# An earlier finish for F1's chunks, wq's second product behind A2's first turn, and F2's squares added up by VectorE

## The chip, the cores and the metric

The kernel runs on all 8 cores of one Trainium2 chip. Each core takes two of the 16 batches and the whole set of weights; the cores don't talk to each other. The metric is the device time of the slowest core, in microseconds (us): 324.51 us as the median of 3 runs of the kernel before (324.3 to 339.58).

TensorE (PE) does matmuls and transposes, VectorE (DVE), ScalarE (ACT) and GpSimd (POOL) do the elementwise work, and SyncE (SP) issues every transfer from memory.

## The reference

Four layers, each an attention over a small context and a feed-forward part, both added to x, with a layer norm ahead of each. The parts that matter here are F1 (32 experts with a router, and a shared one), A2 (attention with keys and values of its own and query weights wq) and F2 (weights quantised to three values, an RMS norm of the hidden values):

```python
x = x + _L1_ffn_ref(_layernorm(x), router_w, router_bias, w_gate, w_up, w_down, sw_gate, sw_up, sw_down)   # F1
x = x + _L2_xattn_ref(_layernorm(x), ctx_512, Wq, Wkv_expand, Wout)                                         # A2
x = x + _L2_ffn_ref(_layernorm(x), w_gate_up, w_proj)                                                       # F2

def ternary_quant(w_fp32, g=64):          # of F2's weights, in groups of 64
    w = w_fp32.astype(bfloat16)
    w_g = w.reshape(-1, g)
    scale = clip(mean(abs(w_g), axis=-1, keepdims=True), 1e-08, None)
    q = clip(round(w_g / scale), -1, 1)
    ...
gu = einsum('bsd,hd->bsh', x, wq_gu)      # F2
gate, up = split(gu, 2, axis=-1)
h = silu(gate) * up
hn = h * rsqrt(mean(h * h, axis=-1) + eps)
return einsum('bsh,dh->bsd', hn, wq_p)
```

x is 16 x 128 x 256; the hidden width of F2 is 1024, so that the mean of its squares goes over eight blocks of 128.

## The kernel before

Everything of a core's 256 tokens stays on the chip; only weights come in. The stages run in this order: A0, wc, F0, A1, F1, wq, A2, wout, F2, A3, F3. An experts stage goes through its hidden units in blocks of 128, one block a step: `gate_up` (TensorE, 12 matmuls of 256 columns in F1, 8 in F2), silu (ScalarE), product of the two sides (VectorE, `mul`), and `down` two steps later (TensorE). In F1, 34 steps, each `down` goes to one of two banks, and VectorE adds it to X, weighed by the router, another step later (`add`); `down(i)` waits for `add(i - 2)`. The last two additions come behind the loop (L1187).

Weights come as fp32 and are split into a high part (ScalarE, `split_high`, L654) and a low part (GpSimd, `split_low`, L531); SP loads a block when GpSimd is done with the one four before it.

**The quantisation of F2's weights** is spread over the earlier stages, in 12 chunks of 512 columns: 0 to 2 in F0, 3 to 9 in F1, 10 and 11 in A2. A chunk has six pieces, which `QUANT_STEPS` puts into successive steps: Qa (ScalarE, absolute value, L708), Qg (ScalarE, sign, L711) and Qs (TensorE, group sums, L1328; VectorE, scale, L1038), Qd (VectorE L1042, L1045), Qr (VectorE L1048, L1051), Qo (VectorE, L1055, writes WQ). `QUANT_AT` says in which steps of F1 the chunks begin: 7, 11, 15, 19, 23, 26 and 29, so that the last one's Qo falls into step 33, the last. SP's loads of QA (L400) stand in its one queue behind the weights of the block that belongs to the chunk two before.

**wq and A2.** The second layer norm's result is turned (TensorE), copied (ScalarE, L687), its low part taken (VectorE, L907), and multiplied by wq, tile by tile: turn 0, product 0, turn 1, product 1. ScalarE does both copies and then a one-element exponential, which loads its table. VectorE does: low part 0, norm of tile 1, copy of product 0, queries of unit 0, low part 1, queries of unit 1, copy of product 1. Then A2 goes through a list of stages written by `order(2)`; the list is walked by every engine, and each does its part of a stage: T (queries turned), K (fillers, matmuls whose result nobody reads), F (scores for the maxima), R (queries turned again with the maxima), S (scores), P (values), O (output turned), and the pieces of chunks put in by `with_quant`. Fillers are issued by `keep_clock(n, ...)`, n matmuls of 512 columns (L1265).

**F2's squares.** ScalarE squares each hidden block (`hidden_high`, L790) into one of two buffers; TensorE multiplies it with a column of ones, 2 tiles a block, adding up over the blocks in PSUM (`squares`, L1515), and ScalarE's next square but one waits for that. VectorE turns the sums into the inverse root's argument (L1200), GpSimd takes the power (L637).

Of the kernel before, what the change touches and what calls it, by code (L numbers as in the profile page):

```python
# [21 lines left out]
P = 128  # L22
# [71 lines left out]
def with_quant(stages, chunks, start):  # L94
# [7 lines left out]
    for i, e in enumerate(stages):  # L102
        res.append(e)
        for j in range(n):
# [5 lines left out]

N_GU = KD * 2 * 8 * P
# [10 lines left out]
         "A2": with_quant(order(2), range(BEFORE_A2, N_TQ), 0), "A3": with_others(order(4), [("H", i, 0) for i in F3_EARLY], 8, 12)}  # L122
# [27 lines left out]
IDLE_LAST = 3  # L150
IDLE_TURN = {"wc": 2, "F0": 13, "F1": 9, "wq": 8, "wout": 2, "F2": 13, "F3": 9}
# [41 lines left out]
def weighed(f):  # L193
# [27 lines left out]
    "w0 w1 w2 w3 d0 d1 d2 d3 d4 d5 d6 d7 whi wlo gate gu sil mul wb ah al dn y ones sq ss ms rms acc half xhalf "  # L221
# [6 lines left out]
QUANT_AT = {F0: (range(3, 3 + 3 * TQ_F0, 3), 0), F1: ((7, 11, 15, 19, 23, 26, 29), TQ_F0 + TQ_A1)}  # L228
# [10 lines left out]
def build(nc, x, ctx, lw, bias_c, bias_r, bias_g, wb, qw, out):  # L239
    stack = ExitStack()  # L240
    with stack:
# [72 lines left out]
        SQ = sb("SQ", [P, 2, T])  # L314

# [333 lines left out]
        def _(act):  # L649
# [34 lines left out]
            def high(name):  # L684
                for t in range(NT):
                    act.wait_ge(S.ln_t, turn_at(name) + t + 1)
                    nc.scalar.copy(XT[:, 0, :, tokens(t)], turn_bank(name, t)[:, 0:D].rearrange("p (c q) -> p c q", c=KD)).then_inc(S.ln_hi, 1)  # L687
# [91 lines left out]
            def experts(f):  # L779
# [6 lines left out]
                def hidden_high(i):  # L786
                    n = f.step + i
                    act.wait_ge(S.mul, n + 1)
                    ge(act, S.ss, i - 1)
                    nc.scalar.activation(SQ[:, i % 2], AV[:, n % HELD], ACT.Square).then_inc(S.sq, 1)  # L790
                    ge(act, S.dn, n - 2)
                    nc.scalar.copy(AH[:, n % 3], AV[:, n % HELD]).then_inc(S.ah, 1)
# [46 lines left out]
            high("wq")  # L839
            first_exp(1)  # L840
            attention(ATT["A2"])
# [12 lines left out]
        def _(dve):  # L854
# [253 lines left out]
            def experts(f, to_stats=None):  # L1108
# [19 lines left out]

                def add(i):

                    n = f.step + i
                    dve.wait_ge(S.dn, n + 1)
                    ge(dve, S.y, i)
                    if i == 2:
                        dve.wait_ge(S.wgt, f.route + 1)
                    for t in range(NT):
                        got = B[4 + n % 2][:, bass.ts(t, D)]
                        if i < 2:
                            last = nc.vector.tensor_tensor(X[:, t], got, X[:, t], ALU.add)
                        else:  # L1140
                            last = nc.vector.scalar_tensor_tensor(out=X[:, t], in0=got, scalar=WGT[:, t, i - 2:i - 1],  # L1141
                                                                  in1=X[:, t], op0=ALU.mult, op1=ALU.add)
                    last.then_inc(S.y, 1)
# [10 lines left out]
                for i in range(f.n):  # L1154
# [10 lines left out]
                    if f is F2 and i >= 1:  # L1165
                        low(i - 1)
                    if f is F1:
# [29 lines left out]
                if f is F2:  # L1197
                    dve.wait_ge(S.ss, f.n)
# [57 lines left out]
        def _(pe):  # L1256
# [73 lines left out]
            def attention(a):  # L1330
# [52 lines left out]
                for stage, n, s in ORDER[a.name]:  # L1383
# [16 lines left out]
                    elif stage == "Qs":  # L1400
                        quant(n, turned("Qs", n))
                    elif stage == "K":
# [31 lines left out]
            def experts(name):  # L1434
# [76 lines left out]
                def squares(i):  # L1511

                    pe.wait_ge(S.sq, i + 1)
                    for t in range(NT):
                        last = nc.tensor.matmul(B[4 + t][:, 0:2], SQ[:, i % 2, tokens(t)], ONES[:], start=i == 0, stop=i == f.n - 1)  # L1515
                    last.then_inc(S.ss, 1)

                def last_downs():

                    for t in range(NT):  # L1520
                        for i in range(f.n - 1 - LAG, f.n):
                            n = f.step + i
                            if f is F2:
                                if t == 0:
                                    squares(i)
# [19 lines left out]
                for i in range(f.n + behind):  # L1545
# [11 lines left out]
                    elif i >= behind:  # L1557
                        squares(i - behind)
                        down(i - behind)
# [33 lines left out]
            for t in range(NT):  # L1593
                turn("wq", t)
                product("wq", t)
# [77 lines left out]
```

## Time and profile before

| what | value |
|---|---|
| median of 3 runs | 324.51 us (324.3 to 339.58) |
| the profiled execution | 325.9 us |
| its span, core 4, the slowest | 324.1 us (321.3 to 324.1) |
| TensorE busy | 301.5 us, 93% |
| VectorE busy | 204.3 us, 63% |
| ScalarE busy | 161.0 us, 50% |
| GpSimd busy | 134.6 us, 42% |
| chain: TensorE, VectorE, ScalarE, issue, DMA | 73%, 9%, 6%, 5%, 3% |

Times in the rows are us from the span's start on core 4 unless another core is named. In a timeline row the first number is the start, the second the time busy, then the engine, the line, the operation and what it writes and reads; in square brackets stands the engine's idle time before it and what ended it. A row can merge several instructions (x4). In the chain of waits each piece has its start, its length and what it is. F1 runs from about 111 to 194 us, wq to 202, A2 to 227, F2 from 235 to 250.

### The profile page before, as it was taken

To read this page: it belongs to the slowest core of one execution; us is meant where nothing else is said; L and a number is where in the kernel's file an instruction comes from. 1 tells how busy PE (TensorE), PEld (TensorE's weight loads), DVE (VectorE), ACT (ScalarE), POOL (GpSimd) and SP (SyncE) were. 2 spreads that over 40 slices of the span, in tenths; PEclk is the share of its full clock that TensorE was granted. 3 is DMA by queue.
4 is the path that set the end of the run, shared out by engine and by line. 5 is a ranking of instruction groups with operands and counts; after the bars stand their busy time and mean duration, and the time that the engine had idled before them with its cause. 6 is when DMAs were issued, how large, how long until landed. Compare 5 with 4: busy or idle time off the path is not lost.

```text
span 324.1 us, 6284 instructions; the slowest of 8 cores (321.3 to 324.1 us)
## 1 busy us (share of the span) xinstructions
PE 301.5 (93%) x2140; PEld 249.5 (77%) x2140; DVE 204.3 (63%) x528; ACT 161.0 (50%) x339; POOL 134.6 (42%) x219
## 2 busy tenths in 40 slices
PE   6798999899999999999999985989999989999996
PEld 4657989785556898999999974867799655589895
DVE  5636656798754463988899986464654875453233
ACT  3695454752774335456655422366256277533310
POOL 4095998791131044977665651031102131103510
PEclk9999799999999799999999998799999999999999
DMA  6571466964120025588777780000000022003200
GB/s 145 179 162 52 117 130 170 228 139 114 48 79 4 3 71 141 141 212 197 184 183 193 207 216 17 0 2 0 2 1 3 0 71 60 2 0 97 68 0 32
DMA packets 21038, 29.76 MB, mean 92 GB/s; under 512 B 2832, under 2 KB 11408, under 8 KB 20880
## 3 DMA queue, kind: packets, MB, share of 16 engines
q1 hardware_dynamic: 21008, 29.37, 35.3%
q8 instruction: 17, 0.28, 0.4%
q14 instruction: 13, 0.11, 0.1%
HBM read 29.10 MB, written 0.26 MB: 91 GB/s over the span
## 4 chain that ended last, share of the span: by engine, by line
PE 73%; DVE 9%; ACT 6%; issue 5%; DMA 3%; POOL 2%; SPq 0%; DVEq 0%; ACTq 0%; POOLq 0%
PE B L1465 16%; PE B L1506 8%; PE B L1467 8%; PE B L1265 5%; PE B L1377 4%; PE B L1508 4%; PE B L1362 4%; PE B L1353 4%; PE B L1340 3%; PE B L1462 2%; PE B L1410 2%; DMA QA<-qw 2%; DVE QX L1073 2%; PE B L1535 1%; DMA X<-x 1%
## 5 line engine op out<-in xcount | busy, mean ns | idle before, releaser
L531 POOL TENSOR_TENSOR WL<-WS,WH 128x256 fp32r<-128x256 f32 x124 | 89.6, 747 | 86.0 <-ACT WH L654 85.7
L1465 PE MATMUL B<-XT,WH 128*128 128x256 f32 x496 | 111.5, 305 | 0.0
L1465 PEld LDWEIGHTS B<-XT,WH 128*128 128x128 f32 x496 | 84.1, 195 | 2.1 <-issue 0.4
L1467 PE MATMUL B<-XT,WL 128*128 128x256 f32 x248 | 65.8, 287 | 0.0
L784 ACT ACTIVATE SIL<-B 128x256 f32<-128x256 f32 x70 | 27.0, 385 | 75.8 <-PE B L1465 73.0
L1114 DVE TENSOR_TENSOR AV<-B,SIL 128x256 f32<-128x256 f32 x70 | 29.4, 421 | 39.4 <-PE B L1465 33.6
L1467 PEld LDWEIGHTS B<-XT,WL 128*128 128x128 f32 x248 | 48.5, 195 | 1.1
L1073 DVE TENSOR_REDUCE QX<-B 128x4 fp32r<-128x512 f32 x48 | 31.6, 688 | 18.4 <-PE B L1353 17.7
L654 ACT CAST WH<-WS 128x512 fp32r<-128x512 f32 x62 | 37.7, 616 | 0.3 <-DMA WS<-wb 0.3
L1506 PE MATMUL B<-WD,AV 128*128 128x256 f32 x136 | 35.0, 379 | 1.2 <-DVE X L1141 1.2
L734 ACT ACTIVATE EX<-B 128x512 f32<-128x512 f32 x48 | 29.1, 607 | 13.9 <-PE B L1362 8.4
L1265 PE MATMUL B<-KS_A,IDENTR 128*128 128x512 f32 (+1 forms) x124 | 34.3, 398 | 0.0
L467 POOL TENSOR_TENSOR RS<-VE,HALF 128x1 f32<-128x1 f32 x16 | 9.1, 566 | 52.0 <-DVE VE L870 52.0
L1506 PEld LDWEIGHTS B<-WD,AV 128*128 128x128 f32 x136 | 23.3, 189 | 3.8 <-issue 1.0
L1141 DVE SCALAR_TENSOR_TENSOR X<-B,WGT,X 128x256 f32<-128x256 f32 x60 | 26.0, 474 | 0.0
L1265 PEld LDWEIGHTS B<-KS_A,IDENTR 128*128 128x128 f32 x124 | 21.5, 193 | 3.6 <-issue 0.8
L1340 PE MATMUL B<-IDENT,QX 128*128 128x128 f32 x128 | 20.2, 284 | 2.8 <-ACT KS_A L666 1.4
L1508 PE MATMUL B<-WD,AV 128*128 128x256 f32 x88 | 21.9, 379 | 0.0
L1377 PE MATMUL B<-EX,VU_A 128*32 128x128 f32 x384 | 20.4, 285 | 0.7 <-ACT EX L734 0.7
L1362 PE MATMUL B<-QXT,KS_A 128*128 128x512 f32 x40 | 19.7, 492 | 1.0 <-ACT QXT L730 1.0
L1340 PEld LDWEIGHTS B<-IDENT,QX 128*128 128x128 f32 x128 | 15.6, 145 | 6.3 <-DVE QX L1073 2.0
L1353 PE MATMUL B<-KS_A,QXT 128*128 128x512 f32 (+1 forms) x48 | 16.6, 399 | 1.6 <-ACT QXT L723 0.6
(195 smaller groups left out, 464.0 us busy)
## 6 DMA issues: line engine op xcount, KB each, us to landing
WS<-wb SPq DMA_DIRECT2D x62, 256.0 KB, 3.4
WD<-wb SPq DMA_DIRECT2D x62, 128.0 KB, 3.4
QA<-qw SPq DMA_DIRECT2D x12, 256.0 KB, 4.4
LWRAW<-lw SPq DMA_DIRECT2D x1, 1072.0 KB, 10.1
X<-x SPq DMA_DIRECT2D x2, 128.0 KB, 3.0
out<-X SPq DMA_DIRECT2D x2, 128.0 KB, 1.8
BC<-bias_c SPq DMA_DIRECT2D x1, 128.0 KB, 9.9
CTX<-ctx SPq DMA_DIRECT2D x1, 64.0 KB, 2.7
```

The source lines that it names most:

```text
L531: last = nc.gpsimd.tensor_tensor(WL[:, idx % RING, cols], WS[:, idx % RAW, cols], WH[:, idx % RING, cols].bitcast(F32), ALU.subtract)
L654: nc.scalar.copy(WH[:, idx % RING], WS[:, idx % RAW]).then_inc(S.whi, 1)
L1073: nc.vector.tensor_reduce(maxima, of_step, AX, ALU.max).then_inc(S.mx, 1)
L1265: nc.tensor.matmul(bank[:, 0:of.shape[1]], by, of, start=True, stop=True)
L1340: last = nc.tensor.transpose(bank[:, tokens(j)], QX[:, n, tokens(j)].bitcast(F32), IDENT[:])
L1353: last = nc.tensor.matmul(B[s % 2][:, bass.ts(i, w)], QXT1[:, n % 2, tokens(j)], keys, start=not a.own_kv, stop=True, skip_group_check=a.o ...
L1362: last = nc.tensor.matmul(B[2 + s % 2][:], KS1[a.keys][:, n, tokens(s)], QXT2[:, n % 2], start=True, stop=True)
L1377: last = nc.tensor.matmul(B[6 + n % 2][bass.ts(j, STRIP), tokens(s)], values_of, EX[:, (q0 + s) % 4, tokens(j)], start=True, stop=True, sk ...
L1465: last = nc.tensor.matmul(bank[:, 0:T], WH[:, k, at], x, start=first, stop=final)
L1467: nc.tensor.matmul(bank[:, 0:T], WL[:, k, at], x, start=False, stop=False)
L1506: last = nc.tensor.matmul(B[4 + n % 2][:, bass.ts(t, D)], hidden, WD[:, idx % RING], start=True, stop=True)
L1508: last = nc.tensor.matmul(B[6 + t][:, 0:D], hidden, WD[:, idx % RING], start=i == 0, stop=i == f.n - 1)
```

## The change

F1's seven chunks begin at steps 7, 11, 14, 17, 20, 23 and 26; SP's loads of QA move with them. In the wq stage the second product becomes a stage "W" of A2's list, behind the first T; four fillers stand between the first turn and its product and four behind the second turn; ScalarE's table load is done between its two copies. In F2 TensorE's squares are done once, in the end: VectorE adds up the squares of blocks 0 to 6 in SQ_SUM, and TensorE multiplies that and the last block's with ones.

```diff
+def with_second_product(stages):
+    return [("T", 0, 0), ("W", 0, 0)] + stages[1:]

-         "A2": with_quant(order(2), range(BEFORE_A2, N_TQ), 0), ...
+         "A2": with_quant(with_second_product(order(2)), range(BEFORE_A2, N_TQ), 0), ...
+IDLE_WQ = 4
-QUANT_AT = {F0: (range(3, 3 + 3 * TQ_F0, 3), 0), F1: ((7, 11, 15, 19, 23, 26, 29), TQ_F0 + TQ_A1)}
+QUANT_AT = {F0: (range(3, 3 + 3 * TQ_F0, 3), 0), F1: ((7, 11, 14, 17, 20, 23, 26), TQ_F0 + TQ_A1)}
+        SQ_SUM = sb("SQ_SUM", [P, T])

 ScalarE
-            def high(name):
-                for t in range(NT):
+            def high(name, *tiles):
+                for t in tiles or range(NT):
...
                     act.wait_ge(S.mul, n + 1)
-                    ge(act, S.ss, i - 1)
-                    nc.scalar.activation(SQ[:, i % 2], AV[:, n % HELD], ACT.Square).then_inc(S.sq, 1)
+                    ge(act, S.sg, i - 2)
+                    nc.scalar.activation(SQ_SUM[:] if i == 0 else SQ[:, i % 2], AV[:, n % HELD], ACT.Square).then_inc(S.sq, 1)
...
-            high("wq")
+            high("wq", 0)
             first_exp(1)
+            high("wq", 1)
             attention(ATT["A2"])

 VectorE
+                def gather(i):
+                    dve.wait_ge(S.sq, i + 1)
+                    ge(dve, S.sg, i - 1)
+                    nc.vector.tensor_tensor(SQ_SUM[:], SQ[:, i % 2], SQ_SUM[:], ALU.add).then_inc(S.sg, 1)
...
                     if f is F2 and i >= 1:
                         low(i - 1)
+                    if f is F2 and i >= 2:
+                        gather(i - 1)
...
-                    dve.wait_ge(S.ss, f.n)
+                    dve.wait_ge(S.ss, 1)

 TensorE
+                    elif stage == "W":
+                        product("wq", 1)
...
-                def squares(i):
-                    pe.wait_ge(S.sq, i + 1)
+                def squares():
+                    pe.wait_ge(S.sg, f.n - 2)
                     for t in range(NT):
-                        last = nc.tensor.matmul(B[4 + t][:, 0:2], SQ[:, i % 2, tokens(t)], ONES[:], start=i == 0, stop=i == f.n - 1)
+                        nc.tensor.matmul(B[4 + t][:, 0:2], SQ_SUM[:, tokens(t)], ONES[:], start=True, stop=False)
+                    pe.wait_ge(S.sq, f.n)
+                    for t in range(NT):
+                        last = nc.tensor.matmul(B[4 + t][:, 0:2], SQ[:, (f.n - 1) % 2, tokens(t)], ONES[:], start=False, stop=True)
                     last.then_inc(S.ss, 1)
...
                                 if t == 0:
-                                    squares(i)
+                                    if i == f.n - 1:
+                                        squares()
                                     pe.wait_ge(S.al, i + 1)
...
                     elif i >= behind:
-                        squares(i - behind)
                         down(i - behind)
...
-            for t in range(NT):
-                turn("wq", t)
-                product("wq", t)
+            turn("wq", 0)
+            keep_clock(IDLE_WQ, B[6], IDENTR[:], KS1["A1"][:, 0])
+            product("wq", 0)
+            turn("wq", 1)
+            keep_clock(IDLE_WQ, B[6], IDENTR[:], KS1["A1"][:, 0])
             pe.wait_ge(S.mask, 4)
             attention(ATT["A2"])
```

`with_quant` places chunk pieces by position in the list. With the list one stage longer, the pieces Qs of chunk 10 and Qa and Qg of chunk 11 stand ahead of scores S 0 0, where they stood behind it; the other pieces keep their neighbours.

## Rows read from the trace of the kernel before

**Rows 1.** The page's part 2: granted clock in 40 slices of the span, in tenths.
```profile
PEclk9999799999999799999999998799999999999999
```
**Rows 2.** The view of the cores: span and mean granted clock.
```profile
core 1: 322.6 us, clock 0.984
core 4: 324.1 us, clock 0.979
```
**Rows 3.** F1 by stretches, VectorE alone: stretch, length, busy (instructions), clock, DMA, GB/s.
```profile
146.80:156.60 9.80, 8.68 (x18) 1.00 0.80 187
166.40:173.50 7.10, 6.30 (x14) 1.00 0.80 205
173.50:180.60 7.10, 6.96 (x16) 1.00 0.79 197
```
**Rows 4.** Timeline of F1's end.
```profile
190.39 0.87 DVE L1141 SCALAR_TENSOR_TENSOR X<-B,WGT,X 128x256 f32<-128x256 f32 x2
191.17 1.04 DVE L1055 TENSOR_TENSOR WQ<-QM,QG 128x512 fp32r<-128x512 bf16 x1
...
192.13 0.87 DVE L1141 SCALAR_TENSOR_TENSOR X<-B,WGT,X 128x256 f32<-128x256 f32 x2
...
193.15 1.10 PE L1506 MATMUL B<-WD,AV 128*128 128x256 f32 x4 [0.64 <-DVE X L1141]
```
**Rows 5.** Timeline of VectorE in F1: the same piece at two places.
```profile
147.94 1.20 DVE L1055 TENSOR_TENSOR WQ<-QM,QG 128x512 fp32r<-128x512 bf16 x1
...
177.60 0.68 DVE L1055 TENSOR_TENSOR WQ<-QM,QG 128x512 fp32r<-128x512 bf16 x1
```
**Rows 6.** Timelines of ScalarE and SP, and the tile QA from 100 to 200 us.
```profile
136.63 0.63 ACT L708 ACTIVATE QU<-QA 128x512 bf16<-128x512 f32 x1
...
146.64 0.43 SPq L400 DMA_DIRECT2D QA<-qw  x1
...
DMA to landing us min/median/max: 4.1/4.4/4.8
```
**Rows 7.** Stretches, busy PE, PEld, DVE, ACT, POOL, clock: twice core 4, then core 1.
```profile
196.20:199.00 2.80, 0.99 (x7) 0.79 (x8) 2.25 (x7) 0.37 (x1) 0.68 (x2) 1.00 0.00 0
204.00:207.90 3.90, 3.47 (x13) 2.75 (x12) 1.81 (x4) 1.95 (x6) 0.00 (x0) 0.61 0.00 0
204.00:207.90 3.90, 3.46 (x21) 2.83 (x21) 2.13 (x5) 2.10 (x6) 0.00 (x0) 0.94 0.00 0
```
**Rows 8.** Timeline of the wq stage.
```profile
200.03 1.28 ACT L678 ACT_TABLE_LOAD   x1
200.21 0.29 DVE L1029 TENSOR_TENSOR QX<-AO,QX 128x128 fp32r<-128x128 f32 x1
...
200.99 0.55 PE L1258 MATMUL B<-LW,XT 128*128 128x256 f32 x1 [1.38 <-DVE XT L907]
```
**Rows 9.** Chain of waits: fillers and turns in A2 and in A3.
```profile
203.46 1.28 PE B L1265 x3
...
206.44 0.80 PE B L1340 x4
...
254.39 0.70 PE B L1265 x3
```
**Rows 10.** Timeline of A2, around the first exponential.
```profile
210.69 0.60 ACT L734 ACTIVATE EX<-B 128x512 f32<-128x512 f32 x1 [0.98 <-PE B L1366]
...
211.76 0.63 PE L1340 MATMUL B<-IDENT,QX 128*128 128x128 f32 x4 [0.44 <-DVE QS L1038]
...
212.85 0.50 PE L1349 MATMUL B<-MQ,IDENTR 128*128 128x512 f32 x1 [0.47 <-ACT QXT L723]
```
**Rows 11.** F2: two rows of the chain, one of the timeline, one of the chain.
```profile
242.71 0.34 PE B L1515 x4
...
244.56 0.34 PE B L1515 x4
...
247.60 0.43 DVE L1127 TENSOR_TENSOR AL<-AV,AH 128x256 fp32r<-128x256 f32 x1 [0.71 <-ACT AH L792]
...
250.22 3.73 PE B L1265 x16
```

More of the change, by code:

```diff
@@ L121 @@
          "A1": with_others(with_quant(order(4), range(TQ_F0, TQ_F0 + TQ_A1), 4), [("H", i, 0) for i in F1_EARLY], 18, 12),
-         "A2": with_quant(order(2), range(BEFORE_A2, N_TQ), 0), "A3": with_others(order(4), [("H", i, 0) for i in F3_EARLY], 8, 12)}
+         "A2": with_quant(with_second_product(order(2)), range(BEFORE_A2, N_TQ), 0), "A3": with_others(order(4), [("H", i, 0) for i in F3_EARLY], 8, 12)}
 TURNED = {a: [e[:2] for e in ORDER[a] if e[0] in ("T", "R", "O", "Qs")] for a in ORDER}
@@ L220 @@
     "axn qh qhi qlo tq q1 f mx rq q2 st ex pv ot tb rd on o qpad "
-    "w0 w1 w2 w3 d0 d1 d2 d3 d4 d5 d6 d7 whi wlo gate gu sil mul wb ah al dn y ones sq ss ms rms acc half xhalf "
+    "w0 w1 w2 w3 d0 d1 d2 d3 d4 d5 d6 d7 whi wlo gate gu sil mul wb ah al dn y ones sq sg ss ms rms acc half xhalf "
     "ld_q0 ld_q1 group q_a q_g q_sum q_s q_d q_m q_r q_k q_out"
```

## The prediction

> **What bounds the kernel now.** I read the page's clock line first [rows 1]: the granted clock is at 9 tenths or more except in one slice near 36 us, one near 108 us and two at 202 to 218 us. The cores differ by what those cost: the slowest is core 4, and core 1, which has the same three dips, is 1.5 us shorter [rows 2]. Core 4's chain of waits has TensorE in most of its pieces, so work taken off TensorE in a stretch that it fills is worth its whole length, and work on another engine only where TensorE is seen to stand for it. Of the three places that the change touches, I then read the timeline and the chain.
>
> F1's end: TensorE's next to last product of F1 had to wait for VectorE [rows 4]. VectorE's last piece of the last chunk (WQ, 1.04 us) stands between two additions to X, and the last product starts at 193.15, 0.64 us of idleness before it, when the addition of 192.13 is done.
>
> The wq stage: TensorE is busy for 0.99 of 2.80 us, and from about 201 to past 207 it runs at 1.2 GHz on core 4; core 1 is back at 2.4 GHz for most of the last stretch [rows 7]. The queries of A2's first unit are ready at 200.21 + 0.29 = 200.50, but TensorE has wq's second product in front of them, waits 1.38 us for its operand, and ends it near 202.60 [rows 8].
>
> F2: each block pays 0.34 us for four matmuls of the squares, once in 1.85 us (244.56 - 242.71), with TensorE filled [rows 11].
>
> **Part 1, the chunks of F1.** The last pieces move from steps 31 to 33 to steps 28 to 30. At the end nothing then stands between the two additions: the second starts one addition's issue behind the first, near 191.1 instead of 192.13, and ends near 192.0 instead of 193.0. The last product starts once the product ahead of it is through (0.86 us of array time after 191.40, so 192.26): **0.9 us** gained, bounds 0 (it waits for something else) and 0.95.
>
> What pays for it is VectorE in steps 11 to 28. No chunk work is added, but it has three steps for a chunk where it had four. At the wide spacing it is busy for 6.30 of 7.10 us in one stretch; at the narrow one, which the kernel already has from step 23 on, 6.96 of 7.10 [rows 3]: full, but TensorE's steps in that stretch are no longer than elsewhere. In the stretch that becomes denser GpSimd also has the own keys to do, and VectorE's 9.80 us hold 8.68 us of work for one four-step cycle. Less one step's own 0.42 + 0.87 = 1.29 less the overlap of about 0.15, that is 7.5 us of work for 7.1 us: some 0.4 us of lag a chunk, for three chunks, 1.2 us. Before TensorE feels it, the addition of a step may be about 1 us late (it ends some 1.2 us into a 2.29 us step). I take 0, bounds 0 and -1.2 us.
>
> Here a rule speaks against the change. The rows: the same WQ piece took 1.20 us beside GpSimd's work and 0.68 us elsewhere [rows 5]. The Trainium skill, SBUF — State Buffer, "Who interferes with whom", says that a VectorE instruction with two SBUF inputs contends with a GpSimd instruction that reads SBUF, and that the later one is blocked for the whole of the other. By that rule a chunk's five such instructions could each stand behind one 0.7 us GpSimd subtraction; this is taken up as a rival below. By it the sum of this part could be -2 us instead of +0.9.
>
> The loads: each chunk's QA comes from an issue about 10.0 us after the chunk two before it was read (146.64 - 136.63), and lands in 4.1 to 4.8 us [rows 6], 14.1 to 14.8 us together. Two chunks are six steps of 2.29 us plus two group products of 0.22, 14.2 us, so a load may come up to 0.6 us late. ScalarE's copy of QA is last in its step, with 0.87 us idle behind it, and TensorE uses the result a step later: 0. SP's order does not change otherwise; the two loads moved past two or three weight loads wait for signs of ScalarE that are long given.
>
> **Part 2, wq and A2's start.** Everything here is told on the clock of before (0.9 us later than it will be). TensorE now does the first turn of A2 right behind four fillers (0.94 us) at 200.6. ScalarE: the table load (1.28 us [rows 8]) starts behind the first copy at 197.9 and is over with its one activation near 199.4, before the second tile's turn is there at 199.6, so it is hidden; ScalarE's part of the queries then comes near 200.3 instead of 201.7. Were it late, it would cost at most the 0.3 us by which it overlaps. The order after that: turn 0, product (its operand is ready at about 200.9), three fillers, both maxima stages, turn 1. At half clock three fillers take 1.28 us and a turn 0.80 us; at full clock 0.70 us and, by the same ratio of 0.55, 0.44 us [rows 9]. The product takes 6 x 0.12 = 0.72 us, the two stages 0.94 us (1.70 at half clock, from 204.74 to 206.44).
> At full clock turn 1 ends at 200.62 + 0.44 + 0.72 + 0.70 + 0.94 + 0.44 = 203.86. Before, 206.44 + 0.80 = 207.24. That is **3.4 us** on core 4. Does the clock stay up? The eight fillers go into the two gaps (1.0 and 1.4 us) in which TensorE stood, so that it is busy for some 4.2 of the 4.9 us before the turn instead of 1.6; in the neighbouring stages with fillers like that the records show full clock. I take it that it stays. On cores whose half clock was short, like core 1, the same step gives about 2.1 us.
>
> **Part 3, the last chunk's place in A2.** By the order's own arithmetic the added stage moves the last chunk's Qs, Qa and Qg ahead of scores 0 (before: behind). ScalarE was idle for 0.98 us ahead of the first exponential, and then made TensorE wait with the two chunk activations in front of the copy for turn 2 [rows 10]. Now they fill the idle time. But TensorE's other turn still waits for VectorE's QS (211.76), so it goes on at about 212.2 instead of 212.85: **0.6 us**, bounds -0.3 (the exponential comes 0.2 us later) and 0.65.
>
> **Part 4, F2's squares.** Five sets of squares go from the running blocks, and of the three in the end two are left (the sum, and the last block's): 6 x 0.34 = 2.05 us less. VectorE adds six sums at the price of the subtraction of the same size, 0.43 us; its block is then 0.42 + 0.43 + 0.43 = 1.28 us against a TensorE block of 1.86 - 0.34 = 1.52 us, and it had 0.71 us idle before each subtraction [rows 11]. ScalarE's block is three activations of about 0.4 us; its wait for TensorE goes. In the end the sixth sum is there about 0.05 to 0.1 us after TensorE asks. So **1.95 us**, bounds 0.4 (VectorE sets the pace) and 2.05. The 16 fillers that follow (3.73 us) start as much earlier, and the queries behind them do too (251.1 against fillers ending at 252.0): nothing comes in between.
> The Trainium skill, TensorE: Matmul & The Clock Gate, "Wait — 56ns, not 53.3ns?", has starts of small matmuls no closer than about 25 ns; at that price the six sets would be worth 0.6 us. The chain has 85 ns for each of these, with a weight load in front, and the row decides.
>
> **The sum.** 0.9 + 3.4 + 0.6 + 1.95 = 6.85 us. The profiled execution took 325.9 us with a span of 324.1, 1.8 us around it: 325.9 - 6.85 = 319.05. The median of the runs is 324.51, 1.4 us less than the profiled run; core 1's span with the 1.8 us gives 324.4, and with the short half clock the sum is 0.9 + 2.1 + 0.6 + 1.95 = 5.55, so 324.5 - 5.55 = 318.95. Both ways **319.0 us**.
>
> **The rivals.**
> 1. *The clock falls all the same* in the wq stage. For: the last F1 steps also have idle time, and the place where a core loses its clock differs by several us between cores. Against: the busy share. Then turn 1 ends at 200.62 + 0.85 + 1.28 + 1.28 + 1.70 + 0.80 = 206.5, 0.7 us better, not 3.4: 325.9 - 4.15 = 321.7. This is also the case in which the fillers don't do what they are put there for. Chance 0.14.
> 2. *VectorE becomes the bound in F1*, moderately: the 1.2 us of lag reach TensorE or grow a little: 320 to 321. Chance 0.09.
> 3. *VectorE becomes the bound in F2*: the blocks stay at 1.85 us because each sum comes between a subtraction and the next product; 1.55 us less gained, 320.6. Against: 0.24 us of slack by the rows. Chance 0.07.
> 4. *Slower than before*: GpSimd's subtractions block VectorE in every dense chunk. Place: steps 11 to 30, one mechanism, the shared read port. It decides from (6.85 + 1.0) / 5 = 1.6 us of lag in each of the five chunk intervals that become or stay narrow. If each of five instructions stood 0.5 us longer (1.20 against 0.68), that is 2.6 us a chunk, 13 us less the 1 us of room and what the idle steps take up, about 5 us net lost: 330. Against: the dense stretch of before already has one GpSimd pair in every step and kept pace. Chance 0.04.
> 5. *More than forecast*: the half clock also costs the slowest core less elsewhere, or the chunk order saves its full 1 us: 317. Chance 0.04.
>
> **How the numbers follow.** The forecast has 0.62, with a range of its own of 317.4 to 320.6. 8 in 10 is 316.9 to 322.2: rivals 1 to 3 lie in it mostly. Less than 318.0 is faster by over 2% (about what a measurement of this kernel can tell from no change): about 0.19 of the forecast's chance and rival 5's 0.04, 0.23. Slower by over 2%, over 331.0, is the upper part of rival 4, 0.03. The rest, 0.74, is within 2%.
>
> **What would show it.** Granted clock 1.00 from F1's end to A2's end, and a turn of A2 directly behind fillers; no piece of WQ between F1's last two additions; no idle time of TensorE ahead of F1's last product; F2's blocks 1.5 us apart; VectorE full in steps 11 to 28, with F1's steps still 2.29 us apart. It would be wrong if the clock line kept its dip near 205 us, if F1's products waited for additions in its middle, or if F2's blocks waited for VectorE.

## The result, and the profile after

The changed kernel took 319.35 us (median of 5 runs, 317.63 to 319.7), the kernel before 324.51: a ratio of 0.9834, with a 95% interval of 0.9813 to 0.9855. That is 5.2 us less, and 0.35 us from the 319.0 forecast. In some executions the cores of one die run at a lower clock and take longer (here 339.58 and 352.63 us for the kernel before); the ratios, here and below, leave such executions out, so that a ratio isn't quite the quotient of two medians. The profiled execution took 317.63 us and was the quickest of the five; what its sisters' 1.7 to 2.1 us more may be is taken up below.

The page's clock line after the change (granted clock in tenths, 40 slices; it answers to [rows 1]):

```profile
PEclk9999999999999799999999999999999999999999
```

The dip near 205 us is gone. The one at the fourteenth slice, near 107 us, is F1's start, with which the change has nothing to do. Core 3 has it and core 0 has not, as the view of the cores shows (span, mean granted clock):

```profile
core 0: 313.2 us, clock 1.000
...
core 3: 315.9 us, clock 0.995
...
core 7: 315.0 us, clock 1.000
```

The fall itself costs 1.5 of the 2.7 us between them (F1's two lengths in the table below). The rest lies ahead of F1: F0, from its first to its last gate/up product, took 34.82 us on core 0 and 36.10 to 36.13 on five others, two of them with a mean clock of 1.000 (cores 4 and 7). F0 differs so between the cores of nearly every profile here; what makes it was not tried.

Timeline of core 3 at F1's end (start, length, engine, line, operation; in brackets the idle time before it and what ended it):

```profile
189.39 1.85 DVE L1154 SCALAR_TENSOR_TENSOR X<-B,WGT,X 128x256 f32<-128x256 f32 x4
...
190.40 2.08 PE L1523 MATMUL B<-WD,AV 128*128 128x256 f32 x8 [0.53 <-DVE X L1154]
```

The two additions to X stand as one group of four, no WQ between them, and TensorE's last two down products run as one group of eight. The 0.64 us of idleness ahead of the last one [rows 4] is gone; ahead of the one before it TensorE still stands for 0.53 us (0.58 before).

The same core in the wq stage, with the table load between the copies and fillers ahead of A2's first turn:

```profile
195.42 1.18 PE L1280 MATMUL B<-KS_A,IDENTR 128*128 128x512 f32 x4
...
196.10 1.28 ACT L685 ACT_TABLE_LOAD   x1
...
197.60 1.19 PE L1280 MATMUL B<-KS_A,IDENTR 128*128 128x512 f32 x4
...
198.46 0.29 DVE L1037 TENSOR_TENSOR QX<-AO,QX 128x128 fp32r<-128x128 f32 x1
...
199.01 0.63 PE L1355 MATMUL B<-IDENT,QX 128*128 128x128 f32 x4 [0.22 <-DVE QX L1037]
...
199.39 0.36 PE L1273 MATMUL B<-LW,XT 128*128 128x256 f32 x1
```

A2's first turn (L1355) comes ahead of wq's second product (L1273 and on), and nothing waits 1.38 us as in [rows 8]. In the chain of waits of this core (start, length, engine, tile, line) the fillers and the turns are those of full clock, 0.69 and 0.45 us where [rows 9] have 1.28 and 0.80; then F2, its blocks and its end:

```profile
200.35 0.69 PE B L1280 x3
...
201.97 0.45 PE B L1355 x4
...
233.83 0.94 PE B L1479 x8
...
235.25 0.94 PE B L1479 x8
...
239.28 0.40 ACT AH L799
239.70 0.44 DVE AL L1135
240.68 0.43 PE B L1532 x4
241.12 0.45 PE B L1535 x4
```

A block is 235.25 - 233.83 = 1.42 us where it was 1.85 [rows 11]. At the end TensorE waits for the last block's two halves (AH on ScalarE, AL on VectorE), and two sets of squares (L1532, L1535) are left.

**Stage lengths.** A total cannot tell 0.8 us from noise, so here and in every experiment I took from the trace of each core the starts of the first weight loads of the stages, and their differences. Between cores that kept their clock they agree within 0.15 us, F3's within 0.3, which is what makes terms of a few tenths readable.

| from ... to (us) | before | after | gained |
|---|---|---|---|
| F1's first to its last gate/up product | 80.43 or 81.92 | 80.44 or 81.93 | 0 |
| that one to F1's last down product | 3.55 | 2.74 | 0.81 |
| that one to A2's first turn | 9.12 to 9.24 | 7.62 | 1.5 |
| A2's first turn to its last value product | 21.84 to 23.22 | 20.88 to 20.92 | 1.0 to 2.3 |
| F2's first product to A3's first turn | 18.64 to 18.77 | 16.76 to 16.79 | 1.98 |
| F3's first product to the end | 37.94 to 38.26 | 37.58 to 37.86 | 0.3 |

F1's two values are without and with the fall of the clock near 107 us: before 3 and 5 cores, after 6 and 2. So such a fall costs 1.5 us. The way from A2's last value product to F2 (9.32 us) and from A3's first turn to F3 (32.4) didn't change.

### The profile page after: what moved, and what is told of

Same layout as the page of the kernel before. It is cut to its first block, busy times and chain, and to the rows that moved or that the text cites. A ratio compares the mean times of both kernels' runs of the same rounds, so it can differ in the third digit from the quotient of the medians.

```text
span 315.9 us, 6262 instructions; the slowest of 8 cores (313.2 to 315.9 us)
## 1 busy us (share of the span) xinstructions
PE 297.3 (94%) x2124; PEld 244.8 (77%) x2124; DVE 205.8 (65%) x534; ACT 160.2 (51%) x339; POOL 134.5 (43%) x219
## 4 chain that ended last, share of the span: by engine, by line
PE 74%; DVE 8%; ACT 6%; issue 5%; DMA 3%; POOL 2%; SPq 0%; DVEq 0%; ACTq 0%; POOLq 0%
PE B L1482 16%; PE B L1523 9%; PE B L1484 8%; PE B L1280 6%; PE B L1525 5%; PE B L1392 4%; PE B L1377 4%; PE B L1368 4%; PE B L1355 3%; PE B L1427 2%; PE B L1479 2%; DVE QX L1081 2%; DMA WS<-wb 2%; PE B L1556 1%; POOL LW L545 1%
## 5 line engine op out<-in xcount | busy, mean ns | idle before, releaser
L1482 PE MATMUL B<-XT,WH 128*128 128x256 f32 x496 | 110.2, 302 | 0.0
L1482 PEld LDWEIGHTS B<-XT,WH 128*128 128x128 f32 x496 | 82.9, 192 | 2.3 <-issue 0.4
L1484 PE MATMUL B<-XT,WL 128*128 128x256 f32 x248 | 65.1, 284 | 0.0
L1122 DVE TENSOR_TENSOR AV<-B,SIL 128x256 f32<-128x256 f32 x70 | 29.5, 422 | 37.6 <-PE B L1482 30.1
L1081 DVE TENSOR_REDUCE QX<-B 128x4 fp32r<-128x512 f32 x48 | 31.5, 688 | 15.1 <-PE B L1368 14.4
L1280 PE MATMUL B<-KS_A,IDENTR 128*128 128x512 f32 (+1 forms) x132 | 35.8, 392 | 0.0
L1280 PEld LDWEIGHTS B<-KS_A,IDENTR 128*128 128x128 f32 x132 | 22.4, 189 | 3.8 <-issue 0.8
L1355 PE MATMUL B<-IDENT,QX 128*128 128x128 f32 x128 | 19.5, 276 | 1.8 <-DVE QS L1046 0.6
L1355 PEld LDWEIGHTS B<-IDENT,QX 128*128 128x128 f32 x128 | 14.8, 140 | 6.0 <-issue 2.1
```

Of the source, the lines that this page charges most:

```text
L1081: nc.vector.tensor_reduce(maxima, of_step, AX, ALU.max).then_inc(S.mx, 1)
L1122: nc.vector.tensor_tensor(AV[:, n % HELD], B[2 + n % 2][:, 0:T], SIL[:, n % 3], ALU.mult).then_inc(S.mul, 1)
L1280: nc.tensor.matmul(bank[:, 0:of.shape[1]], by, of, start=True, stop=True)
L1355: last = nc.tensor.transpose(bank[:, tokens(j)], QX[:, n, tokens(j)].bitcast(F32), IDENT[:])
L1482: last = nc.tensor.matmul(bank[:, 0:T], WH[:, k, at], x, start=first, stop=final)
L1484: nc.tensor.matmul(bank[:, 0:T], WL[:, k, at], x, start=False, stop=False)
```

## The experiments

Theory A was that the edits act each at its place by the terms of the sum, and that the fillers of the wq stage are what keeps TensorE's clock. Theory B was that the clock there depends on something else (the order, or chance), or that other terms carry the gain. The ratios are to the kernel before on the same chip, with 95% intervals. The kernel before was profiled only with the changed kernel's first run, so the stage lengths are compared with that profile.

**1. The chunk places alone.** Only this of the change is kept:

```
-QUANT_AT = {... F1: ((7, 11, 15, 19, 23, 26, 29), ...)}
+QUANT_AT = {... F1: ((7, 11, 14, 17, 20, 23, 26), ...)}
```

> The kernel before with the seven earlier chunks alone. My theory: 0.8 to 0.9 us less, all of it between F1's last gate and up product and its last down product (3.55 us from the one to the other before, 2.75 after); F1's 34 steps stay at 80.4 us from the first to the last product, because VectorE keeps pace. Rival (VectorE or GpSimd falls behind in the dense steps): F1's steps take 81 us or more and the total is 0 to 2 us worse. The time: 323.6 us, ratio 0.997.

326.27 us, ratio 1.0009 [0.9988, 1.0029]. F1's end is 2.74 to 2.78 us on all eight cores, the full 0.8 us. The total doesn't show it: 0.997 was expected, and the interval leaves out a gain of 0.8 us. In the profiled execution F1 took 81.6 to 86.0 us, since cores ran at a granted 0.81 once or twice in it, for 3.5 to 15 us at a time. A stretch of core 0 (stretch, length, then busy time and instructions of TensorE, its weight loads, VectorE, ScalarE and GpSimd, granted clock, DMA share, GB/s):

```profile
176.00:181.00 5.00, 5.00 (x33) 4.72 (x32) 4.28 (x11) 1.78 (x4) 2.60 (x4) 0.81 0.72 185
```

TensorE is full there, so idleness didn't bring this down. The earlier chunks aren't what lengthens F1: for each us at 0.81 (and without the falls of 1.5 us) it took 0.13 to 0.14 us more here, and as much in experiments 2 and 3, where the chunks are at their old places. Experiments 1 to 4 share this disturbance, and the kernel before took 326.30 us beside them and 324.4 beside the later ones; it wasn't profiled there. So for experiments 1 to 4 the stages decide, and why experiment 1's total shows nothing of its 0.8 us is not settled.

**2. The wq order with its fillers alone** (F1's and F2's edits undone).

> The kernel before with the wq part alone (second product behind A2's first turn, table load between the copies, four fillers twice, chunk pieces moved by one place). My theory: the largest part, 2.4 to 3.8 us less by core between F1's last down product and A2's last value product (31.1 to 32.4 us before, 28.5 after), and the granted clock at 1.0 from 195 to 225 us on every core. Rival (the clock needs F1's earlier end too, since F1's last steps leave TensorE idle twice): a core still falls to 1.2 GHz, and the gain is about 1 us on it. The time: 321.6 us, ratio 0.991.

324.09 us, ratio 0.9921 [0.9887, 0.9955]. From the last down product to A2's first turn 7.62 to 7.83 us, A2 20.88 to 20.93 us, and no fall of the clock in the stage on any core. So this edit carries its 2.5 to 3.8 us by itself. F3's start, untouched, lost its clock on one core (core 5; 39.47 us from F3's first product to the end). This core in the wq stage:

```profile
200.00:206.00 6.00, 5.34 (x34) 4.32 (x33) 3.84 (x11) 3.47 (x10) 0.00 (x0) 1.00 0.01 3
```

**3. F2's squares alone** (the other two edits undone).

> The kernel before with F2's squares added up by VectorE alone. My theory: 1.95 to 2.0 us less, all in F2 (18.76 us from its first product to A3's first turn before, 16.8 after). Rival (part of F2's gain came from an earlier or later start, or is given back in A3): less than 1.5 us in F2, or A3 longer by more than 0.2 us. The time: 322.5 us, ratio 0.994.

325.84 us, ratio 0.9986 [0.9957, 1.0014]; 0.994 was expected. F2 to A3 took 16.67 to 16.79 us, 2.0 us gained as expected. But 1.15 us of it went again in a place that none of the theories named: on all eight cores the clock fell at F3's start, and F3 took 39.06 to 39.28 us to the end instead of 37.95.

Those 1.15 us are two effects. The fall costs 1.5 us, as in F1. And F3 became 0.37 us shorter: 16 us into it, before a down product, two of TensorE's weight loads stand 0.37 us further apart (1.22 us from the one to the other, not 0.85) on all cores of the three kernels without the squares' edit (before, experiments 1 and 2), and on none of the eleven with it. So this gain comes with the edit, though it lies in F3; the prediction has no term for it, and what makes it is not known. Two stretches of core 0:

```profile
277.50:281.50 4.00, 3.38 (x23) 2.76 (x21) 2.23 (x7) 0.37 (x2) 0.55 (x1) 1.00 0.00 0
280.00:286.00 6.00, 5.45 (x33) 5.24 (x33) 2.74 (x17) 2.60 (x5) 0.00 (x0) 0.72 0.01 3
```

The clock falls with F3's first gate/up product, at 281.5 us. TensorE is recorded as busy for 3.38 of the 4.00 us ahead of it; 0.55 us of the rest is one wait, described in experiment 5.

**4. The change without its fillers in wq.**

```
-IDLE_WQ = 4
+IDLE_WQ = 0
```

> The changed kernel without the eight fillers of the wq stage (IDLE_WQ is 0). Theory A (the fillers keep the clock, and that is what the wq part lives on): the granted clock falls to 0.5 for 3 to 7 us near 198 to 206 us on most cores, A2's first stages run at half speed, and the total is 1.5 to 3 us above the changed kernel's: 321 to 322 us. Theory B (the new order alone is worth the gain, since nothing of TensorE's waits for anything that long any more): no more than 0.3 us above, 319.4 us, with the clock up.

322.84 us, ratio 0.9892 [0.9857, 0.9927]. All eight cores fall to half clock in the stage, for 3.4 or 6.8 us; A2 takes 22.34 to 23.65 us instead of 20.9, the way to it 7.62 to 8.44. Core 4:

```profile
198.00:204.00 6.00, 4.84 (x19) 4.28 (x18) 2.25 (x8) 2.42 (x6) 0.00 (x0) 0.54 0.00 0
```

The order is the same and the clock falls: theory A holds. The two stretches together take 30.0 to 31.5 us, against 28.5 with fillers and 31.0 to 32.4 before: in this order the fillers are worth 1.5 to 2.9 us, and the order without them about 1. (Experiment 2, from the same series, kept its clock in this stage with them.) F3's start fell here, too, on five of the eight cores.

**5. The changed kernel once more**, to see which cores fall where.

> The changed kernel once more, on the chip of the single parts. If the falls of the clock at F3's start come by chance of where a core's stage lies (my theory by now: with the wq fall gone, nothing steers it), some two to four of the eight cores have one near 278 us (in the first look at it none had, and that run was 1.7 us faster than its sisters), and the time is 0.983 to 0.985 of the kernel before. Rival: F3's start never falls in this kernel, and the single part's fall there (all eight cores with the squares alone) was an effect of the chip: then no core shows it.

318.99 us, ratio 0.9838 [0.9808, 0.9867]. Falls near 33 us on cores 0 and 6, near 107 us on 0, 2, 4 and 5, at F3's start on 1 and 3 (39.10 and 39.17 us to the end instead of 37.6). The slowest core, 0, had two of them (span 316.3); core 7 had none (313.8). F3's start on core 3 (the fall begins at 276.5 us; first the 4.00 us ahead of it), and the stretch near 107 us on core 0:

```profile
272.50:276.50 4.00, 3.38 (x23) 2.77 (x21) 2.23 (x8) 0.38 (x2) 0.55 (x1) 1.00 0.00 0
276.00:280.00 4.00, 4.00 (x23) 4.00 (x23) 1.55 (x11) 1.85 (x3) 0.00 (x0) 0.57 0.02 4
```

```profile
104.00:112.00 8.00, 7.40 (x47) 6.95 (x46) 3.70 (x15) 2.65 (x5) 0.55 (x1) 0.79 0.01 3
```

What stands ahead of both is the same code: the second tile's turn, a wait of 0.55 us for ScalarE's XT, and the router's products of few columns. The timeline of core 0 of the changed kernel's first profile, at F3's start:

```profile
274.02 0.44 PE L1301 MATMUL B<-IDENT,XN 128*128 128x128 f32 x2
...
275.01 0.24 PE L1320 MATMUL B<-LW,XT 128*128 128x8 f32 x1 [0.55 <-ACT XT L694]
...
275.68 0.36 PE L1482 MATMUL B<-XT,WH 128*128 128x256 f32 x1
```

This core kept its clock, and its 4.00 us ahead of F3's first gate/up product hold 3.38 us of work, the same as where it fell. So the rows ahead of the place don't tell which core will fall.

**6. Two fillers in that wait**, added to the changed kernel at the starts of F1 and F3:

```
+                    elif name in FIRST_TILE_EARLY:
+                        keep_clock(2, B[1], IDENTR[:], KS1["A1"][:, 0])
```

> The changed kernel with two more fillers behind the second turn of F1 and of F3, in the 0.55 us in which TensorE waits for ScalarE's copy there. Theory: falls at F1's start (near 107 us) and at F3's start (near 278 us) come from the router's small products and this wait, although TensorE counts as busy for most of it; 0.47 us of fillers in a 0.55 us gap cost nothing and take away both, 1.3 us each on the cores that had them: 1.3 to 2 us below the changed kernel. Rival: two fillers are too few, the falls stay, the same time within 0.3 us.

316.94 us (316.77 to 317.79), ratio 0.9773 [0.9747, 0.98], against 0.9838 for the changed kernel on the same chip: 2.05 us between the medians, and the intervals don't meet. F1 is 80.44 us and F3 37.6 us on all eight cores, no stage is longer. Core 3, the 4.00 us ahead of F3's first gate/up product, and its start (compare the core's rows in experiment 5):

```profile
271.70:275.70 4.00, 3.86 (x25) 3.04 (x23) 2.23 (x8) 0.38 (x2) 0.55 (x1) 1.00 0.00 0
276.00:280.00 4.00, 4.00 (x36) 4.00 (x35) 2.76 (x18) 2.48 (x5) 0.00 (x0) 1.00 0.00 0
```

The tally over all profiles says the same. Cores whose clock fell at the two places, over all profiles:

| profiles | at F1's start | at F3's start |
|---|---|---|
| without the squares' edit (before, experiments 1 and 2) | 12 of 24 | 1 of 24 |
| with it, without these two fillers (after, experiments 3, 4, 5, 7, 8, 9) | 21 of 56 | 21 of 56 |
| with these two fillers (experiments 6, 10, 11, 12) | 0 of 32 | 0 of 32 |

**7. Fillers in the old wq order.** Four fillers behind each turn, the second product ahead of A2's first turn, ScalarE's table load behind both copies and the last chunk at its old place, all as before; F1's and F2's edits kept.

> The changed kernel with the wq stage as it was before (both products ahead of A2, both copies ahead of the table load, chunk pieces in their old places), but with four fillers behind each of its two turns. Theory A (most of the part is the order): from F1's last down product to A2's last value product 30.2 to 30.8 us, the clock stays at 1.0 there, and the total is 1.7 to 2.2 us above the changed kernel. Theory B (most of it is the clock): 29 to 29.5 us, about 0.8 us above.

320.31 us, ratio 0.987 [0.9841, 0.9898]. From the last down product to A2's end 8.72 + 21.23 = 29.95 us, between the theories. No fall of the clock in the stage (three cores fell at F3's start). So of before's 31.0 to 32.4 us the fillers take 1.0 to 2.4, and the order, the table load and the chunk's place together take the other 29.95 - 28.53 = 1.4. The chain of core 0 shows the cost of the old order at full clock: the second product (0.71 us and its wait) lies between the two turns of the path.

```profile
198.88 0.56 PE B L1348 x4
199.44 0.71 PE B L1273 x3
...
201.34 0.45 PE B L1348 x4
```

**8. The last chunk behind A2's first scores, as before** (the order's stages are swapped after the chunk is put in, not ahead of it).

> The changed kernel with the last two chunks' pieces of A2 where they stood before (scores 0 ahead of Qs of chunk 10 and of Qa and Qg of chunk 11), everything else changed. Theory: A2 from its first turn to its last value product takes 21.4 us instead of 20.9, because ScalarE's two chunk activations again stand in front of its copy for turn 2: 0.5 us. Rival (the place is hidden, the whole of A2's gain is the clock and the order of the product): 20.9 us.

318.38 us, ratio 0.9806 [0.9776, 0.9836]. A2 takes 21.65 to 21.68 us on every core, 0.76 more than 20.90 (0.5 was expected). The total doesn't show it; its interval overlaps the changed kernel's, which ran on another chip. Core 1, timeline:

```profile
206.14 0.60 ACT L741 ACTIVATE EX<-B 128x512 f32<-128x512 f32 x1 [0.98 <-PE B L1381]
...
206.64 0.62 ACT L715 ACTIVATE QU<-QA 128x512 bf16<-128x512 f32 x1
207.16 0.62 ACT L718 ACTIVATE QG<-QA 128x512 bf16<-128x512 f32 x1
...
208.31 0.49 PE L1364 MATMUL B<-MQ,IDENTR 128*128 128x512 f32 x1 [0.46 <-ACT QXT L730]
```

It is the picture of [rows 10] again: 0.98 us of idleness ahead of the exponential, then two chunk activations in front of the copy. In the changed kernel (core 3) the QG stands ahead of the exponential, which doesn't wait; what holds TensorE is VectorE's QS:

```profile
205.30 0.62 ACT L718 ACTIVATE QG<-QA 128x512 bf16<-128x512 f32 x1
...
205.86 0.60 ACT L741 ACTIVATE EX<-B 128x512 f32<-128x512 f32 x1
...
206.89 0.63 PE L1355 MATMUL B<-IDENT,QX 128*128 128x128 f32 x4 [0.61 <-DVE QS L1046]
```

**9. More work for VectorE in F1.** Each of its chunks in F0 and F1 gets one more product of a full chunk (0.42 us), written where nothing else is lost:

```
+                    if by_dve:
+                        nc.vector.tensor_tensor(QD[:, k], QM[:, k], QG[:, k], ALU.mult)
```

> The changed kernel with one more VectorE instruction for each chunk of F0 and F1, of about 0.4 to 0.8 us (the product of Qo a second time, into a scratch buffer). It asks for the room that VectorE has in the dense steps. If demand was 6.96 of 7.1 us for three steps and the room about 1 us, F1's steps take 1 to 2 us longer and F1's end is pushed. If VectorE has more room than that (its additions may come later than I think before TensorE stands), F1 stays within 0.3 us.

The profiled execution took 318.27 us (ratio 0.9816 [0.9779, 0.9853]). F1 is 80.44 or 81.92 us and its end 2.74, as without the addition; only the way from F0's last product to A1 grew, from 5.64 to 5.88 us. Core 0 of the changed kernel, then the same stretches here:

```profile
146.00:153.50 7.50, 7.50 (x54) 7.01 (x54) 7.00 (x16) 4.78 (x10) 5.55 (x10) 1.00 0.64 192
161.00:168.00 7.00, 7.00 (x50) 6.59 (x49) 6.86 (x16) 3.80 (x8) 4.22 (x6) 1.00 0.66 185
```

```profile
146.00:153.50 7.50, 7.50 (x55) 7.02 (x54) 7.12 (x17) 4.75 (x11) 5.56 (x10) 1.00 0.72 194
161.00:168.00 7.00, 7.00 (x50) 6.57 (x50) 6.93 (x17) 3.93 (x9) 4.12 (x7) 1.00 0.65 178
```

VectorE is at 0.95 and 0.99 of the stretches and TensorE is still full: the "full" VectorE of the changed kernel sets nothing. Its busy time rose by only 0.12 and 0.07 us, though the added product is recorded with 0.41 us: it starts 0.33 us ahead of the next one, an idle gap closed, and the piece Qd took 0.70 us in place of 0.83. So VectorE's recorded busy time is no measure of what it could still take.

**10. Fewer fillers elsewhere**, in experiment 6's kernel: ahead of A3 13 for 16, ahead of F2 11 for 13.

> The changed kernel with two fillers behind the second turns of F1 and F3, and fewer fillers where TensorE's own fillers end last: 13 instead of 16 ahead of A3, 11 instead of 13 ahead of F2's first turn. Theory: A3's first turn comes 0.6 to 0.7 us sooner after F2's first product (16.1 instead of 16.8 us), F2's first product 0.3 to 0.45 us sooner after A2's last value product (8.9 instead of 9.3 us), the clock stays; 1.0 us below the kernel with the fillers in the gaps. Rival: fewer fillers leave VectorE's chain as the bound at once or let the clock fall: the same time or 1 us worse.

316.24 us, ratio 0.9752 [0.9725, 0.9779]. A2's last product to F2 is 0.44 us shorter, F2 to A3's first turn 0.23 (0.6 to 0.7 were expected: the queries aren't there sooner), A3 to F3 0.17. In sum 0.84 us where 1.0 was expected, and no new fall; the total is within the intervals of experiment 6's.

**11. More fillers at F0's start**, in experiment 6's kernel: 17 for 13 ahead of it, three for two behind its first turn.

> The changed kernel with the two gap fillers, and with F0's turn filled too: 17 instead of 13 fillers ahead of its first turn (0.6 us of waiting there now), 3 instead of 2 behind it. Theory: the falls near 33 us, which three of eight cores had, are gone, the slowest core gains 1.3 us in F0, and the eight spans lie within 1.5 us of each other. Rival: the small products of the router weigh too much there, the falls stay.

316.69 us, ratio 0.976 [0.9737, 0.9784]. No core falls near 33 us (in experiments 6 and 10 three and four did, in 12 again none), and all spans lie within 313.3 to 314.4 us.

**12. Experiments 10 and 11 together.**

> All of these together: the changed kernel, gap fillers in F1's and F3's turns, more in F0's, fewer ahead of F2 and A3. Theory: the gains add up, 0.968 to 0.972 of the kernel before, 314.5 to 315.5 us. Rival: where fillers are fewer the clock falls on some core, and it is no better than the kernel with the gap fillers alone (0.977).

315.75 us (315.35 to 317.81), ratio 0.9745 [0.9706, 0.9784]: the lowest median of this study, 8.7 us below before, though 0.968 to 0.972 was expected, and 6, 10, 11 and 12 can't be told apart by their intervals. Seven spans lie within 0.3 us (313.1 to 313.4). The eighth, core 6 with 316.1 us, made its execution (317.81) the slowest of the four. It lost its clock at a fourth place, in F0 at 65.0 us, and this fall has a cause of its own. A chunk's QA, issued at 55.05 us, landed 7.4 us later (4.7 to 4.9 us on core 5); ScalarE stood for it, and TensorE behind ScalarE, 1.82 us before the clock fell. F0 took 38.58 us on this core and 35.41 to 35.47 on the others, 3.1 us for the wait and the fall together. Timelines of core 6:

```profile
55.05 0.43 SPq L407 DMA_DIRECT2D QA<-qw  x1
...
62.48 0.63 ACT L715 ACTIVATE QU<-QA 128x512 bf16<-128x512 f32 x1 [1.56 <-DMA QA<-qw]
...
63.38 0.37 PE L1484 MATMUL B<-XT,WH 128*128 128x256 f32 x1 [1.82 <-ACT QU L715]
```

## Why the prediction was right, and where its steps missed

**F1's end**: 0.9 forecast, 0.81 measured, and by this edit alone (experiment 1). The wait named in [rows 4] went. TensorE's other wait for VectorE, 0.58 us ahead of the next to last product, had no term in the sum, and 0.53 us of it stayed.

**VectorE's lag in F1**: taken at 0, which held, but the step under it failed. I had 7.5 us of work for 7.1 us of TensorE, 0.4 us of lag a chunk, from a mean over [rows 3]. In the stretch where the own keys are made, TensorE's steps are longer too, as its transposes come in between: three of them take 7.5 us, and VectorE's 7.00 us fit. No lag builds up, and experiment 9 shows room for another 0.42 us a chunk. So the "1 us of room" that was to absorb the lag was never used. A VectorE row of core 3 in the stretch that became denser, and its neighbours on VectorE and GpSimd:

```profile
147.58 0.68 DVE L1063 TENSOR_TENSOR WQ<-QM,QG 128x512 fp32r<-128x512 bf16 x1
...
149.50 0.83 DVE L1050 TENSOR_TENSOR QD<-QS,QU 128x512 bf16<-128x512 bf16 x1
```

```profile
146.20 1.42 POOL L538 TENSOR_TENSOR WL<-WS,WH 128x256 fp32r<-128x256 f32 x2
148.62 1.43 POOL L538 TENSOR_TENSOR WL<-WS,WH 128x256 fp32r<-128x256 f32 x2 [1.00 <-ACT WH L661]
```

WQ takes the undisturbed 0.68 us and not the 1.20 of [rows 5]: it now starts just as GpSimd's pair ends, at 147.62. QD, which starts inside the next pair, takes 0.83 us, and 0.42 at its shortest. So contention of the kind that the Trainium skill states in SBUF — State Buffer, "Who interferes with whom", is there; but QD's median is 0.83 us before the change as well, and the -2 us that this part could have been by the rule did not come. Rivals 4 (slower, 330) and 2 did not come true: F1 is 80.44 us where the clock stays.

**The wq stage and A2's start**: 3.4 us on core 4 with part 3's 0.6, so 4.0; measured 32.36 - 28.53 = 3.8. On a core like core 1 2.7; measured 31.13 - 28.51 = 2.6. (Core 4's two low slices in [rows 1] lie at 194 to 211 us, not at 202 to 218 as the prediction has it; no term used that.) The path was right in its pieces: from the start of turn 0 to the end of turn 1 the sum had 3.24 us, and core 3 shows 199.01 to 201.81 + 0.60, 3.40. Rival 1 (the clock falls all the same) did not come true with fillers and did without them (experiment 4). That the fillers keep the clock was only argued then; now it is shown by taking them out of the new order, and by putting them into the old one (experiment 7).

**The last chunk's place**: 0.6 forecast, 0.76 by experiment 8.

**F2's squares**: 1.95 forecast, 1.98 measured, but two misses cancel. A block fell by 0.43 us, not 0.34: to the row's four matmuls comes the time around them, so a set of four cost 107 ns each. Six sets would be 2.6 us. The end gave 0.6 us back: TensorE is now at the last block before ScalarE's AH and VectorE's AL, waits 0.43 us for them, and the two sets that are left take 0.43 and 0.45 us in place of 0.34. Core 3:

```profile
238.20 0.43 DVE L1135 TENSOR_TENSOR AL<-AV,AH 128x256 fp32r<-128x256 f32 x1
238.54 0.42 DVE L1140 TENSOR_TENSOR SQ_SUM<-SQ,SQ_SUM 128x256 f32<-128x256 f32 x1
...
240.18 0.39 PE L1549 MATMUL B<-WQ,AH 128*128 128x256 f32 x1 [0.43 <-DVE AL L1135]
```

The prediction saw the sixth sum as the one thing that could be late there, by 0.05 to 0.1 us; it was the split of the last block. By the 25 ns that the Trainium skill has as the floor between starts of small matmuls (TensorE: Matmul & The Clock Gate, "Wait — 56ns, not 53.3ns?") the estimate was 0.6 us; the trace has 107 ns for these matmuls with a weight load each, above that floor, so the row was the better price. Rival 3 did not come true: the blocks are 1.42 us, shorter than the 1.52 forecast.

**The whole**: that the forecast met the median within 0.35 us is in part luck. For a core like core 1 the sum had 5.55 us, and the stages give 0.81 + 2.6 + 1.98 + 0.37 = 5.8 (the last is F3's, which the prediction doesn't have); for a core like core 4 the sum had 6.85 and the stages give 7.0. The medians gained 5.2. The two profiled executions, for which the other way of the forecast stood, gained 8.3 and not 6.85: core 4 before and core 3 after differ by another 0.97 us ahead of F1, which no edit touches.

So a cost is missing between stages and medians, 0.6 us or more: falls at F3's start, where before no core fell. Each costs 1.5 us, and as the slowest of eight counts, one such core can be enough. In the first profiled execution none fell there. Its slowest core had a mean clock of 0.995 (one fall); the slowest cores of its sisters had 0.984 to 0.989, which fits one or two falls more and so their 1.7 to 2.1 us, but where those falls lay was not recorded. Experiment 5 (two cores of eight) and experiment 6 (none, and 2.05 us less, F1's falls gone with them) point the same way.

**Open**: which cores fall at F3's start, and how many. It was one core of 24 without the squares' edit, and eight, five, three, two, two, one and none of eight in the seven kernels with it and without experiment 6's fillers, though the two stages ahead of it (F2 and A3) are equal within 0.15 us and the 4.00 us ahead hold 3.38 to 3.40 us of work in all of them. In the five of these seven kernels without stretches at 0.81, 14 cores fell at F1's start and 8 at F3's, and none at both. What is shown is that the same code falls or doesn't by what came earlier, and that two fillers in its 0.55 us wait end it.

## What to carry over

Cost each edit at the place where a named wait ends, and check it afterwards by stage lengths of every core: terms of 0.8 us were exact to 0.1 there while totals hid them. Read the stretch that ends where the clock falls, not one that ends a microsecond earlier. A place where TensorE waits half a microsecond among small matmuls can lose the clock even if it never did before the edit; look there after any change that moves the work ahead of it, and put fillers into the wait itself, where they cost nothing. On eight cores the slowest counts, so a fall that two cores have can set the time of the whole execution.

## What the runs showed of the hardware

- The clock fell at F3's start after a single wait of 0.55 us. In the 4.00 us ahead of F1's and of F3's first gate/up product TensorE was busy for 3.38 to 3.41 us on every core of the ten kernels without experiment 6's fillers; the clock fell in 33 of these 80 cases at F1's start and in 22 of 80 at F3's. With the fillers it was busy for 3.85 to 3.88 us, and the clock fell in none of 64. A fall costs 1.5 us at either place (81.93 against 80.44 us for F1, 39.10 against 37.6 for F3).
- Apart from the wq stage and the last 3 us of the program, cores fell at three places (near 33 and 107 us, and at F3's start), different ones in each execution of the same kernel, though the code and the work ahead were the same. Filling one place left the others as they were. The one fall at 65 us (experiment 12) followed 1.82 us in which TensorE stood for a late load.
- A VectorE instruction of 0.42 us at its shortest took 0.83 us beside GpSimd's subtractions, at the median and before as after the change, and F1 was no longer for it.
- In the profiles of experiments 1 to 4, which ran one after the other, cores stood at a granted 0.81 for 3.5 to 15 us at a time in F1 while TensorE was full, and F1 took up to 86.0 us instead of 80.4. They did so in pairs: in experiment 1 cores 0 and 1 from 174 us on, cores 2 and 3 from 121 and from 170 us on. The other profiles have none of it, with F1's code partly the same; what brings it was not tried.
